# Attention output of a two-layer tower: probabilities times projection first, then the values, with no transposed softmax

## The chip, the cores and the metric

The kernel runs on one core of a Trainium2 chip. The metric is device time in microseconds (us) from start to end of one execution. Engines are called PE (TensorE matmul), PEld (TensorE weight load), DVE (VectorE), ACT (ScalarE), POOL (GpSimd) and SP (SyncE, which issues DMAs).

## What is computed

The program generates tokens for 8 batches of 256 positions by 256 features, and then runs two layers on each: attention, a gated feed-forward part, a second attention-like mixing part, and a second feed-forward part. All is f32. The change touches the first attention alone, which attends over features, not over positions:

```python
h = layernorm(x) * norm_w + norm_b
qkv = h @ qkv_w.T + qkv_b                      # [n, 256 positions c, 3*256]
q, k, v = split(qkv)
w = softmax(einsum('ncq,nck->nqk', q, k/16), axis=2)   # 256 x 256 per batch
a = einsum('nqk,nck->ncq', w, v)
out = a @ proj_w.T + proj_b + x
```

In words, with W for the probabilities (q by k), V for the values (c by k) and P for the transposed projection (q by d): out = (V Wᵀ) P, plus a bias and the input.

## The kernel before, in words

After a preamble (some 97 us: generated tokens, turned weights) each batch is a list of named steps. A step such as "scores" or "decay" is one function per engine that has work in it; every engine runs its own functions strictly in the order of one common list, and semaphores tie them together. An engine that has no function in a step passes over it. There are four lists. FILL starts batches 0 and 1. HALF is written once and unrolled for n = 1 to 4 in a hardware loop and for n = 5 and 6 behind it: six halves, each carrying three batches at once: "mix" steps (second layer's mixing) of batch n, "ff" steps (its tail) of batch n-1 and "next" steps (first layer, with the attention) of batch n+1. DRAIN ends batches 6 and 7 and has no step of the first attention.

Results go to 8 PSUM banks; seven of them are given out in turn to the steps that make a result (table RESULTS), and "skip" entries take a turn without using it. PE waits for `full`/`emptied` semaphores of banks. Per batch the attention does, before the change:

- qk, scores (PE, 2 and 1 banks); DVE row maximum; ACT two exponentials into slot EX, with row sums, which empty the bank of scores;
- vT: PE makes the values feature-major, ACT adds the bias (two ACTIVATEs, L916) into VT;
- probsT (PE): waits for vT and scores to be emptied, four 128x128 transposes of EX (helper line L1516); ACT copies them out into PT (L783);
- attT (PE, L1581): four products of PT with VT;
- DVE's attT: waits for the exponentials, reciprocal of the row sums (L1200), waits for the bank, and scales its two halves from PSUM into AT_ (L1205);
- attn_out (PE, L1532): four products of AT_ with the projection; DVE adds the residual (L1213) and takes moments.

In a half the list reads ..., head_norm, decay, vT, skip0, value, probsT, query, gatedT, attT, mix_out, key, factors, gate, attn_out, apply4, keys, ... Of these DVE has functions in head_norm (ending at L1379), decay (L1287 to L1298), attT, mix_out (L1385, then moments), factors (L1307 to L1311), gate and attn_out. ACT has decay, vT, value, probsT, gatedT, factors (four exponentials, L981 to L985, and a masked copy), gate. The step keys (PE, L1678) waits for DVE's products of the step factors.

A matmul of f32 with 256 columns is two records in the trace (so a group of four products is "x8"); a transpose is one.

Of the kernel before, what the change touches and what calls it, by code (L numbers as in the profile page):

```python
# [30 lines left out]
P = 128  # L31
TT = T // P
# [27 lines left out]
for _n, _o, _i in WEIGHTS:  # L60
# [17 lines left out]
        ("next", "scores"), ("ff", "head_root"), ("ff", "head_norm"), ("mix", "decay"), ("next", "vT"),  # L78
        ("skip", "skip0"), ("mix", "value"), ("next", "probsT"), ("mix", "query"), ("ff", "gatedT"), ("next", "attT"), ("ff", "mix_out"),
        ("mix", "key"), ("mix", "factors"), ("mix", "gate"), ("next", "attn_out"), ("ff", "apply4"), ("mix", "keys"),  # L80
# [6 lines left out]
FILL = [("norm0", 0), ("norm0", 1), ("apply1", 0), ("apply0", 0), ("hT", 0), ("apply1", 1), ("qk", 0),  # L87
        ("scores", 0), ("vT", 0), ("base", 0), ("apply0", 1), ("probsT", 0), ("attT", 0),
        ("attn_out", 0), ("hT", 1), ("apply2", 0), ("xT0", 0), ("ffn_kr", 0), ("ffn_v", 0), ("qk", 1), ("base", 1),
        ("apply3", 0), ("vT", 1), ("xT1", 0), ("scores", 1), ("lowrank", 0), ("probsT", 1), ("mixA", 0), ("attT", 1),  # L90
        ("low", 0), ("mixB", 0), ("decay", 0), ("attn_out", 1), ("key", 0), ("value", 0), ("query", 0), ("factors", 0),
# [13 lines left out]
           "apply0": 0, "apply1": 0, "apply2": 0, "apply3": 0, "apply4": 0, "hT": 1, "qk": 2, "vT": 1, "scores": 1,  # L105
           "probsT": 1, "attT": 1, "attn_out": 1, "xT0": 1, "ffn_kr": 2, "ffn_v": 1, "xT1": 1, "lowrank": 1,
           "mixA": 3, "mixB": 2, "low": 1, "key": 1, "value": 1, "gate": 1, "decay": 2, "query": 1, "factors": 0,
# [42 lines left out]
Y_BANK = 7  # L150
SKIPS = ("skip0", "skip1")
START = {"first": 4, "loop": 0, "tail": 0, "last": 0}
# [90 lines left out]
def mk_vit_tower(nc, t_in, out):  # L243
    kd = nc.dram_tensor("generated_tokens", (B * HI, T, LO), f32, kind="Internal").ap()
    ctx = ExitStack()
    with ctx:
# [54 lines left out]
        def slot(u, s, n=1):  # L301
            return arena[u][:, s * 512:(s + n) * 512]

        def two(u, s):

            return slot(u, s).rearrange("p (a b) -> p a b", a=2)

        H, XN, TN, N0, BASE = 0, 1, 29, 21, 31

        HTs, QK, VT, EX, PT, AT_ = 13, 15, 17, 18, 19, 20  # L310
        XR, XK, RELU, KSQ, TANH, GATED, MID = 22, 23, 24, 25, 26, 27, 28
# [15 lines left out]
        def bank2(b):  # L327
            return banks[b][:, :].rearrange("p (a b) -> p a b", a=2)
# [38 lines left out]
        def at(name, g, k=None):  # L367

            s, n = NAMES[name]
            return s, g * n + (n if k is None else k)  # L370
# [14 lines left out]

        for name, n in [("base_ready", 1), ("h_ready", 1), ("max_ready", 1),
                        ("x_turned", 1), ("xk_ready", 1), ("ksq_ready", 1),
                        ("xm_ready", 1), ("mixed", NMIX),
                        ("tanh_g", 1), ("cs_ready", 1), ("csb_ready", 1), ("cf_ready", 1), ("cb_ready", 1),
                        ("ef_ready", 1), ("eb_ready", 1), ("rf_ready", 1), ("kf_ready", 1),  # L390
                        ("rfm_ready", 1), ("rbm_ready", 1), ("low_copied", 16), ("squared", 1),
                        ("affine_ready", 1),
                        ("gated_ready", 1), ("ve_ready", 1), ("xxx_ready", 1), ("tanh_gate", 3)]:
            product(name, n)
# [379 lines left out]
        def _(act):  # L774
# [130 lines left out]
            def copied(step, dst, k=0):  # L905
                def f(p):
                    b, v = p.result(step, k)
                    copy_out(slot(p.u, dst), b, v)
                return f
# [103 lines left out]
            def gate_up(c):  # L1013
                def f(p):
# [9 lines left out]
                      "vT": lambda p: affine(p, VT, "vT", 0, ACT.Identity, "v_bias"), "scores": scores,  # L1024
                      "probsT": copied("probsT", PT), "xT0": turned, "ffn_kr": ffn_kr,
                      "xT1": transposed("xT1"), "lowrank": lowrank, "low": low, "value": copied("value", VV),
# [8 lines left out]
        def _(dve):  # L1035
# [158 lines left out]

            def attT(p):

                u = p.u
                b, v = p.result("scores")
                dve.wait_ge(emptied[b], v)
                chain_.link(p, vc.reciprocal(ssum[u][:, 2:4], ssum[u][:, 0:2]))  # L1200
                b, v = p.result("attT")
                dve.wait_ge(full[b], v)
                dve.wait_ge(*at("base_ready", p.g))
                for qt in range(FT):
                    last = vc.tensor_scalar(two(u, AT_)[:, qt, :], bank2(b)[:, qt, :], ssum[u][:, 2 + qt:3 + qt],  # L1205
                                            None, ALU.mult)
                last.then_inc(emptied[b], 1)

            def attn_out(p):
                u = p.u  # L1210
                b, v = p.result("attn_out")
                dve.wait_ge(full[b], v)
                vc.tensor_tensor(slot(u, MID), banks[b][:, :], slot(u, BASE), ALU.add).then_inc(emptied[b], 1)  # L1213
                dve.wait_ge(emptied[b], v)
                moments(p, 2, two(u, MID))
# [188 lines left out]
            def down(p):  # L1404
# [4 lines left out]

            run(dve, {"norm0": norm0, "qk": qk, "scores": scores, "attT": attT,  # L1410
                      "attn_out": attn_out, "xT0": xT0, "ffn_v": ffn_v, "xT1": xT1, "mixA": mix("mixA"),
# [8 lines left out]
        def _(pe):  # L1420
# [83 lines left out]
            def wait_emptied(p, step, k=0):  # L1504

                b, v = p.result(step, k)
                pe.wait_ge(emptied[b], v)

            def transposes(p, step, s):

                transposed_to(free_bank(p, step), p, s)
# [24 lines left out]
            def tok(u, s):  # L1536
                return lambda kt, tt: two(u, s)[:, kt, tt * P:(tt + 1) * P]
# [31 lines left out]

            def probsT(p):  # L1570
                wait_emptied(p, "vT")
                wait_emptied(p, "scores")
                transposes(p, "probsT", EX)

            def attT(p):
                u = p.u
                wait_emptied(p, "probsT")
                b = free_bank(p, "attT")
                for qt in range(FT):
                    for kt in range(FT):  # L1580
                        last = mm(bank2(b)[:, qt, :], two(u, PT)[:, kt, qt * P:(qt + 1) * P],  # L1581
                                  two(u, VT)[:, kt, :], start=(kt == 0), stop=(kt == FT - 1))
                last.then_inc(full[b], 1)

            def attn_out(p):
                wait_emptied(p, "attT")
                token_major(free_bank(p, "attn_out"), "proj", tok(p.u, AT_))

# [180 lines left out]
            def down(p):  # L1769
# [3 lines left out]

            run(pe, {"hT": after_norm("hT", 1, N0), "qk": qk, "vT": v_feature, "scores": scores, "probsT": probsT,
                     "attT": attT,
                     "attn_out": attn_out, "xT0": after_norm("xT0", 2, TN), "ffn_kr": ffn_kr, "ffn_v": ffn_v,
# [34 lines left out]
```

## Time and profile before

| what | value |
|---|---|
| median of 3 runs | 631.74 us (631.1 to 636.15) |
| the profiled execution's own time | 630.47 us |
| its span, first to last instruction | 628.7 us |
| busy: PE / PEld / DVE / ACT / POOL | 552.2 / 439.6 / 419.0 / 265.7 / 210.3 us |
| mean granted TensorE clock | 0.954 of full |

Busy time is the time in which an engine had an instruction running. The ends of matmuls are modelled. A row of the timeline gives the start from the span's start, the duration, engine, line, operation, output and inputs with shapes, the number of instructions, and in brackets how long the engine had been idle ahead of it and which instruction ended that.

### The profile page before, as it was taken

What the parts mean: (1) busy time and instruction counts of PE and PEld (TensorE: products, weight loads), DVE (VectorE), ACT (ScalarE), POOL (GpSimd) and SP (SyncE); (2) the same over time, 40 slices, a digit from 0 to 9 for tenths busy, and PEclk for the clock granted to TensorE, in tenths of its full rate; (3) what the DMA queues carried; (4) which work ended last, traced back from release to release, by engine and by line L of the source; (5) the groups of instructions that cost most, each with busy time, mean ns of one, the idle gap of its engine ahead of it and who ended that gap; (6) DMA issues with size and microseconds to landing.
All of it is one profiled execution on the core that took longest, in us unless ns stands there. A gap on an engine that the chain in (4) does not pass through costs nothing.

```text
span 628.7 us, 12375 instructions
## 1 busy us (share of the span) xinstructions
PE 552.2 (88%) x4597; PEld 439.6 (70%) x4597; DVE 419.0 (67%) x931; ACT 265.7 (42%) x593; POOL 210.3 (33%) x298
## 2 busy tenths in 40 slices
PE   4926996489889999999999999999999999985997
PEld 4826973367666787778677768776788687764776
DVE  6897721347659874986598669756965886585642
ACT  2724555123543553455245514552643354214320
POOL 3199602014514522352225222423251342044000
PEclk9957999799879999999999999999999999977999
DMA  8901331010010001000100010000000000000000
GB/s 251 261 1 36 74 66 17 0 18 1 1 18 2 1 2 34 1 2 2 37 2 1 10 26 1 2 1 17 2 1 1 19 1 1 18 1 1 1 18 17
DMA packets 29916, 15.12 MB, mean 24 GB/s; under 512 B 18536, under 2 KB 28448, under 8 KB 29856
## 3 DMA queue, kind: packets, MB, share of 16 engines
q1 hardware_dynamic: 29856, 14.30, 9.0%
q8 instruction: 40, 0.66, 0.4%
q14 instruction: 20, 0.16, 0.1%
HBM read 10.11 MB, written 4.19 MB: 23 GB/s over the span
## 4 chain that ended last, share of the span: by engine, by line
PE 53%; DVE 24%; ACT 8%; POOL 7%; issue 6%; DMA 1%; SPq 0%; DVEq 0%; ACTq 0%; POOLq 0%
PE bank L1524 16%; PE bank L1532 12%; PE bank L1706 5%; PE bank L1516 3%; DVE arena L1268 3%; PE bank L1739 3%; PE bank L1490 3%; ACT arena L887 2%; DVE arena L1295 2%; DVE arena L1287 2%; POOL arena L655 2%; PE bank L1430 2%; POOL arena L725 2%; PE bank L1690 1%; PE bank L1425 1%
## 5 line engine op out<-in xcount | busy, mean ns | idle before, releaser
L1524 PE MATMUL bank<-arena,weightsT 128*128 128x256 f32 x640 | 151.9, 390 | 3.0 <-DVE arena L1225 2.3
L1532 PE MATMUL bank<-weightsT,arena 128*128 128x256 f32 x576 | 135.8, 386 | 7.4 <-DVE arena L1311 4.9
L1524 PEld LDWEIGHTS bank<-arena,weightsT 128*128 128x128 f32 x640 | 120.8, 193 | 27.5 <-issue 7.5
L1532 PEld LDWEIGHTS bank<-weightsT,arena 128*128 128x128 f32 x576 | 109.0, 192 | 27.1 <-issue 8.8
L725 POOL TENSOR_TENSOR arena<-arena,xT 128x512 f32<-128x512 f32 x40 | 46.6, 1190 | 106.9 <-DVE arena L1268 106.9
L1329 DVE COPY_PREDICATED arena<-above,bank 128x256 f32<-128x256 int32 x128 | 46.1, 437 | 33.9 <-ACT arena L1000 33.9
L1000 ACT ACTIVATE arena<-bank 128x256 f32<-128x256 f32 x128 | 38.8, 389 | 35.0 <-PE bank L1706 35.0
L684 POOL TENSOR_SCALAR shift<-meanvar 128x2 f32<-128x2 f32 x24 | 4.6, 192 | 145.9 <-DVE meanvar L1172 145.9
L1490 PE MATMUL bank<-arena 128*64 128x32 f32 x1024 | 35.2, 236 | 19.7 <-POOL arena L655 18.9
L783 ACT ACTIVATE arena<-bank 128x512 f32<-128x512 f32 x56 | 33.5, 600 | 41.1 <-PE bank L1516 15.0
L1516 PE MATMUL bank<-ident,arena 128*128 128x128 f32 x224 | 35.9, 287 | 15.9 <-ACT arena L887 9.1
L1490 PEld LDWEIGHTS bank<-arena 128*64 128x64 f32 x1024 | 34.8, 154 | 20.1 <-issue 20.1
L1516 PEld LDWEIGHTS bank<-ident,arena 128*128 128x128 f32 x224 | 25.3, 143 | 27.5 <-ACT arena L887 10.3
L1706 PE MATMUL bank<-arena 32*128 32x256 f32 x512 | 38.3, 414 | 5.5 <-DVE arena L1329 5.5
L1268 DVE SCALAR_TENSOR_TENSOR arena<-bank,vec,arena 128x256 f32<-128x256 f32 x80 | 33.5, 477 | 8.8 <-POOL arena L725 4.3
L1706 PEld LDWEIGHTS bank<-arena 32*128 32x128 f32 x512 | 24.3, 192 | 14.5 <-issue 12.9
L887 ACT ACTIVATE arena<-arena,shift,rstd 128x256 f32<-128x256 f32 x48 | 26.2, 598 | 16.4 <-POOL shift L687 16.4
L1551 PE MATMUL bank<-weightsT,arena 128*128 128x512 f32 x64 | 29.5, 604 | 1.4 <-ACTq L924 1.3
L655 POOL TENSOR_TENSOR arena<-arena 128x1792 f32<-128x1792 f32 x7 | 25.4, 3636 | 2.8 <-PE bank L1490 2.7
L1408 DVE TENSOR_TENSOR out_sb<-bank,arena 128x512 f32<-128x512 f32 x8 | 5.5, 691 | 29.6 <-PE bank L1532 29.6
L731 POOL TENSOR_TENSOR arena<-arena 128x512 f32<-128x512 f32 x8 | 10.1, 1267 | 41.3 <-DVE arena L1287 41.3
L1017 ACT ACTIVATE arena<-bank 128x512 f32<-128x512 f32 x24 | 14.4, 600 | 22.0 <-PE bank L1524 22.0
(198 smaller groups left out, 942.4 us busy)
## 6 DMA issues: line engine op xcount, KB each, us to landing
generated_tokens<-out_sb SPq DMA_DIRECT2D x16, 128.0 KB, 2.7
tokens_in<-generated_tokens SPq DMA_DIRECT2D x16, 128.0 KB, 2.9
out<-out_sb SPq DMA_DIRECT2D x8, 256.0 KB, 2.1
arena<-in_x SPq DMA_DIRECT2D x2, 512.0 KB, 4.9
arena<-in_L_attn_qkv_w SPq DMA_DIRECT2D x1, 768.0 KB, 7.4
arena<-in_L_ffn_w_gate SPq DMA_DIRECT2D x1, 768.0 KB, 10.3
arena<-in_L_ffn_w_up SPq DMA_DIRECT2D x1, 768.0 KB, 11.9
arena<-in_L_ffn_w_down SPq DMA_DIRECT2D x1, 768.0 KB, 11.6
```

Source lines behind the costliest of these rows:

```text
L655: pl.tensor_tensor(cross[i % 2][:, :, :, 1:HI], cbT[:, 1, :, ts].rearrange("p b t -> p t b").unsqueeze(3) .to_broadcast([P, TC, B, HI - 1] ...
L725: pl.tensor_tensor(two(u, XF + f), two(u, TMP[f % 2]), xT[u][:, :, 1:T + 1], ALU.add)\
L783: ac.activation(dst, banks[b][:, :] if src is None else src, ACT.Copy).then_inc(emptied[b], 1)
L887: last = ac.activation(two(p.u, dst)[:, tt, :], x[:, tt, :], ACT.Identity, bias=shift[k][:, shift_at + tt:shift_at + tt + 1], scale=rstd[k ...
L1000: ac.activation(slot(p.u, AB, 8)[:, k * 256:(k + 1) * 256], banks[b][:, 0:256], ACT.Copy)\
L1268: last = vc.scalar_tensor_tensor(out=two(u, TMP[f % 2])[:, ft, :], in0=bank2(b)[:, ft, :], scalar=vcol(name, ft), in1=two(u, DX)[:, ft, :] ...
L1329: vc.copy_predicated(slot(p.u, AB, 8)[:, k * 256:(k + 1) * 256], above[:, :, :].rearrange("p e i -> p (e i)").bitcast(i32), banks[b][:, 25 ...
L1490: last = mm(banks[b][h * B * HI:(h + 1) * B * HI, t * LO:(t + 1) * LO], part[:, tl].rearrange("p b a -> p (b a)"), qt[:, i * TC + tl, :], ...
L1516: last = nc.tensor.transpose(bank2(b)[:, ft, tt * P:(tt + 1) * P], two(p.u, s)[:, tt, ft * P:(ft + 1) * P], ident[:, :])
L1524: last = mm(bank2(b)[:, ft, :], w(name, kt, c0 + ft * P, P), x[:, kt, :], start=(kt == 0), stop=(kt == FT - 1))
L1532: last = mm(bank2(b)[:, tt, :], x(kt, tt), w(name, kt, 0, D), start=(kt == 0), stop=(kt == kts - 1))
L1706: last = mm(banks[bs[q]][:, x * 256:(x + 1) * 256], two(u, ks_)[rows, ft, jb * P:(jb + 1) * P], slot(u, rs_, 2)[rows, (ft * 2 + jb) * 256: ...
```

## The change

The product is re-associated: out = V (Wᵀ P). The step probsT becomes "probs": no PE and no ACT work, but DVE's reciprocal and two scalings, now from EX in SBUF into slot PR in SBUF, which raise the semaphore probs_ready. The step attT becomes "joined": PE waits for probs_ready and multiplies PR (as it stands, no transpose is needed) with the projection; ACT copies the result out into JOINT. attn_out multiplies VT with JOINT. DVE's wait for base_ready moves to attn_out. The list keeps its order; a "skip2" behind probs takes the turn of the bank that probsT had, in HALF only.

```diff
-        ("skip", "skip0"), ("mix", "value"), ("next", "probsT"), ("mix", "query"), ("ff", "gatedT"), ("next", "attT"), ("ff", "mix_out"),
+        ("skip", "skip0"), ("mix", "value"), ("next", "probs"), ("skip", "skip2"), ("mix", "query"), ("ff", "gatedT"), ("next", "joined"), ("ff", "mix_out"),
...
-        ("scores", 0), ("vT", 0), ("base", 0), ("apply0", 1), ("probsT", 0), ("attT", 0),
+        ("scores", 0), ("vT", 0), ("base", 0), ("apply0", 1), ("probs", 0), ("joined", 0),
...
-        ("apply3", 0), ("vT", 1), ("xT1", 0), ("scores", 1), ("lowrank", 0), ("probsT", 1), ("mixA", 0), ("attT", 1),
+        ("apply3", 0), ("vT", 1), ("xT1", 0), ("scores", 1), ("lowrank", 0), ("probs", 1), ("mixA", 0), ("joined", 1),
...
# ACT
-                      "probsT": copied("probsT", PT), "xT0": turned, "ffn_kr": ffn_kr,
+                      "joined": copied("joined", JOINT), "xT0": turned, "ffn_kr": ffn_kr,
...
# DVE
-            def attT(p):
+            def probs(p):
                 u = p.u
                 b, v = p.result("scores")
                 dve.wait_ge(emptied[b], v)
                 chain_.link(p, vc.reciprocal(ssum[u][:, 2:4], ssum[u][:, 0:2]))
-                b, v = p.result("attT")
+                for qt in range(FT):
+                    last = vc.tensor_scalar(two(u, PR)[:, qt, :], two(u, EX)[:, qt, :], ssum[u][:, 2 + qt:3 + qt],
+                                            None, ALU.mult)
+                last.then_inc(at("probs_ready", p.g)[0], 1)
+
+            def attn_out(p):
+                u = p.u
+                b, v = p.result("attn_out")
                 dve.wait_ge(full[b], v)
                 dve.wait_ge(*at("base_ready", p.g))
-                for qt in range(FT):
-                    last = vc.tensor_scalar(two(u, AT_)[:, qt, :], bank2(b)[:, qt, :], ssum[u][:, 2 + qt:3 + qt],
-                                            None, ALU.mult)
-                last.then_inc(emptied[b], 1)
...
# PE
+            def joined(p):
+                u = p.u
+                pe.wait_ge(*at("probs_ready", p.g))
+                b = free_bank(p, "joined")
+                for kt in range(FT):
+                    for qt in range(FT):
+                        last = mm(bank2(b)[:, kt, :], two(u, PR)[:, qt, kt * P:(kt + 1) * P], w("proj", qt, 0, D),
+                                  start=(qt == 0), stop=(qt == FT - 1))
+                last.then_inc(full[b], 1)
+
+            def attn_out(p):
+                u = p.u
                 wait_emptied(p, "vT")
-                wait_emptied(p, "scores")
-                transposes(p, "probsT", EX)
-
-            def attT(p):
-                u = p.u
-                wait_emptied(p, "probsT")
-                b = free_bank(p, "attT")
-                for qt in range(FT):
+                wait_emptied(p, "joined")
+                b = free_bank(p, "attn_out")
+                for tt in range(TT):
                     for kt in range(FT):
-                        last = mm(bank2(b)[:, qt, :], two(u, PT)[:, kt, qt * P:(qt + 1) * P],
-                                  two(u, VT)[:, kt, :], start=(kt == 0), stop=(kt == FT - 1))
+                        last = mm(bank2(b)[:, tt, :], two(u, VT)[:, kt, tt * P:(tt + 1) * P], two(u, JOINT)[:, kt, :],
+                                  start=(kt == 0), stop=(kt == FT - 1))
                 last.then_inc(full[b], 1)
```

## Rows read from the trace of the kernel before

**Rows 1.** The page: span, PE's busy time, granted clock in 40 slices of the span

```profile
span 628.7 us, 12375 instructions
PE 552.2 (88%) x4597; PEld 439.6 (70%) x4597; DVE 419.0 (67%) x931; ACT 265.7 (42%) x593; POOL 210.3 (33%) x298
PEclk9957999799879999999999999999999999977999
```

**Rows 2.** Busy by stretch, one half: length, PE, PEld, DVE, ACT, POOL, then clock

```profile
186.40:246.80 60.40, 58.71 (x400) 46.15 (x400) 44.29 (x103) 26.45 (x63) 20.28 (x30) 1.00 0.04 9
```

**Rows 3.** Waits of PE, 186 to 548 us: us in total, times, longest

```profile
PE bank L1516 <- ACT arena L916: 3.9, 6, 0.8
```

**Rows 4.** Timeline of one half (n = 3), all engines, 322.3 to 334 us

```profile
324.16 0.60 PE L1516 MATMUL bank<-ident,arena 128*128 128x128 f32 x4
324.49 1.60 PEld L1581 LDWEIGHTS bank<-arena 128*128 128x128 f32 x8
324.96 1.73 DVE L1295 TENSOR_SCALAR arena<-arena 128x256 f32<-128x256 f32 x2
325.00 1.27 POOL L731 TENSOR_TENSOR arena<-arena 128x512 f32<-128x512 f32 x1 [5.96 <-DVE arena L1287]
326.32 1.89 PE L1532 MATMUL bank<-weightsT,arena 128*128 128x256 f32 x8
327.06 0.61 DVE L1295 TENSOR_SCALAR arena<-arena 128x256 f32<-128x256 f32 x2
327.18 0.63 ACT L981 ACTIVATE arena<-arena 128x512 f32<-128x512 f32 x1 [1.78 <-DVE arena L1298]
328.04 0.16 DVE L1200 RECIPROCAL ssum<-ssum 128x2 f32<-128x2 f32 x1
328.42 0.88 DVE L1205 TENSOR_SCALAR arena<-bank,ssum 128x256 f32<-128x256 f32 x2 [0.21 <-DVE ssum L1200]
329.21 0.68 DVE L1385 TENSOR_TENSOR arena<-bank,arena 128x512 f32<-128x512 f32 x1
332.87 0.68 DVE L1311 TENSOR_TENSOR arena<-bank,arena 128x512 f32<-128x512 f32 x1
333.62 0.42 PEld L1678 LDWEIGHTS bank<-ident,arena 128*128 128x128 f32 x4 [0.63 <-issue]
```

**Rows 5.** The same steps in the first half and in the last (timelines)

```profile
202.63 1.60 PEld L1581 LDWEIGHTS bank<-arena 128*128 128x128 f32 x8
206.16 0.16 DVE L1200 RECIPROCAL ssum<-ssum 128x2 f32<-128x2 f32 x1
...
504.56 1.60 PEld L1581 LDWEIGHTS bank<-arena 128*128 128x128 f32 x8
507.97 0.16 DVE L1200 RECIPROCAL ssum<-ssum 128x2 f32<-128x2 f32 x1
513.29 0.42 PEld L1678 LDWEIGHTS bank<-ident,arena 128*128 128x128 f32 x4 [0.23 <-issue]
```

**Rows 6.** Timeline of FILL, batch 0, 107 to 117 us

```profile
108.10 0.17 DVE L1200 RECIPROCAL ssum<-ssum 128x2 f32<-128x2 f32 x1 [1.09 <-ACT arena L931]
109.66 0.60 ACT L783 ACTIVATE arena<-bank 128x512 f32<-128x512 f32 x1
110.31 3.26 PE L1581 MATMUL bank<-arena 128*128 128x256 f32 x8 [0.80 <-ACT arena L783]
114.60 1.99 PE L1532 MATMUL bank<-weightsT,arena 128*128 128x256 f32 x8 [1.03 <-DVE arena L1205]
```

**Rows 7.** DRAIN: PE by stretch (length, busy, granted clock), and two timeline rows

```profile
570.00:575.00 5.00, 4.45 (x12) 0.50 0.00 0
551.80:558.00 6.20, 6.20 (x24) 0.50 0.00 0
551.75 1.12 PE L1639 MATMUL bank<-arena,decay_w 128*64 128x128 f32 x8 [2.26 <-POOL arena L725]
569.85 3.75 PE L1532 MATMUL bank<-weightsT,arena 128*128 128x256 f32 x8 [4.90 <-DVE arena L1311]
```

More of the change, by code:

```diff
@@ L105 @@
            "apply0": 0, "apply1": 0, "apply2": 0, "apply3": 0, "apply4": 0, "hT": 1, "qk": 2, "vT": 1, "scores": 1,
-           "probsT": 1, "attT": 1, "attn_out": 1, "xT0": 1, "ffn_kr": 2, "ffn_v": 1, "xT1": 1, "lowrank": 1,
+           "probs": 0, "joined": 1, "attn_out": 1, "xT0": 1, "ffn_kr": 2, "ffn_v": 1, "xT1": 1, "lowrank": 1,
            "mixA": 3, "mixB": 2, "low": 1, "key": 1, "value": 1, "gate": 1, "decay": 2, "query": 1, "factors": 0,
@@ L150 @@
 Y_BANK = 7
-SKIPS = ("skip0", "skip1")
+SKIPS = ("skip0", "skip1", "skip2")
 START = {"first": 4, "loop": 0, "tail": 0, "last": 0}
@@ L308, in mk_vit_tower @@
         H, XN, TN, N0, BASE = 0, 1, 29, 21, 31
-        HTs, QK, VT, EX, PT, AT_ = 13, 15, 17, 18, 19, 20
+        HTs, QK, VT, EX, PR, JOINT = 13, 15, 17, 18, 19, 20
         XR, XK, RELU, KSQ, TANH, GATED, MID = 22, 23, 24, 25, 26, 27, 28
@@ L384, in mk_vit_tower @@
         normed = [sem(f"normed{u}") for u in range(2 * STREAMS)]
-        for name, n in [("base_ready", 1), ("h_ready", 1), ("max_ready", 1),
+        for name, n in [("base_ready", 1), ("h_ready", 1), ("max_ready", 1), ("probs_ready", 1),
                         ("x_turned", 1), ("xk_ready", 1), ("ksq_ready", 1),
@@ L1200, in attT @@
                 chain_.link(p, vc.reciprocal(ssum[u][:, 2:4], ssum[u][:, 0:2]))
-                b, v = p.result("attT")
-                dve.wait_ge(full[b], v)
-                dve.wait_ge(*at("base_ready", p.g))
                 for qt in range(FT):
-                    last = vc.tensor_scalar(two(u, AT_)[:, qt, :], bank2(b)[:, qt, :], ssum[u][:, 2 + qt:3 + qt],
+                    last = vc.tensor_scalar(two(u, PR)[:, qt, :], two(u, EX)[:, qt, :], ssum[u][:, 2 + qt:3 + qt],
                                             None, ALU.mult)
-                last.then_inc(emptied[b], 1)
+                last.then_inc(at("probs_ready", p.g)[0], 1)
             def attn_out(p):
@@ L1212, in attn_out @@
                 dve.wait_ge(full[b], v)
+                dve.wait_ge(*at("base_ready", p.g))
                 vc.tensor_tensor(slot(u, MID), banks[b][:, :], slot(u, BASE), ALU.add).then_inc(emptied[b], 1)
@@ L1408, in down @@
                 vc.tensor_tensor(out_sb[p.u][:, :, :], bank2(b), two(p.u, HF), ALU.add).then_inc(emptied[b], 1)
-            run(dve, {"norm0": norm0, "qk": qk, "scores": scores, "attT": attT,
+            run(dve, {"norm0": norm0, "qk": qk, "scores": scores, "probs": probs,
                       "attn_out": attn_out, "xT0": xT0, "ffn_v": ffn_v, "xT1": xT1, "mixA": mix("mixA"),
@@ L1568, in scores @@
                 last.then_inc(full[b], 1)
-            def probsT(p):
-                wait_emptied(p, "vT")
-                wait_emptied(p, "scores")
-                transposes(p, "probsT", EX)
-            def attT(p):
-                u = p.u
-                wait_emptied(p, "probsT")
-                b = free_bank(p, "attT")
-                for qt in range(FT):
-                    for kt in range(FT):
-                        last = mm(bank2(b)[:, qt, :], two(u, PT)[:, kt, qt * P:(qt + 1) * P],
-                                  two(u, VT)[:, kt, :], start=(kt == 0), stop=(kt == FT - 1))
+            def joined(p):
+                u = p.u
+                pe.wait_ge(*at("probs_ready", p.g))
[4 more added lines that the diff above has]
+                                  start=(qt == 0), stop=(qt == FT - 1))
                 last.then_inc(full[b], 1)
             def attn_out(p):
-                wait_emptied(p, "attT")
-                token_major(free_bank(p, "attn_out"), "proj", tok(p.u, AT_))
+                u = p.u
+                wait_emptied(p, "vT")
+                wait_emptied(p, "joined")
+                b = free_bank(p, "attn_out")
+                for tt in range(TT):
+                    for kt in range(FT):
+                        last = mm(bank2(b)[:, tt, :], two(u, VT)[:, kt, tt * P:(tt + 1) * P], two(u, JOINT)[:, kt, :],
+                                  start=(kt == 0), stop=(kt == FT - 1))
+                last.then_inc(full[b], 1)
             def ffn_kr(p):
@@ L1772, in down @@
                             lambda kt, tt: two(p.u, HM + kt // 2)[:, kt % 2, tt * P:(tt + 1) * P], kts=HT)
-            run(pe, {"hT": after_norm("hT", 1, N0), "qk": qk, "vT": v_feature, "scores": scores, "probsT": probsT,
-                     "attT": attT,
+            run(pe, {"hT": after_norm("hT", 1, N0), "qk": qk, "vT": v_feature, "scores": scores, "joined": joined,
                      "attn_out": attn_out, "xT0": after_norm("xT0", 2, TN), "ffn_kr": ffn_kr, "ffn_v": ffn_v,
```

## The prediction

> **What bounds the kernel now.** I read the page first. PE is busy 88% of the span and the clock is granted nearly in full except near both ends [rows 1]. Busy time by stretch then shows what kind of bound it is: in one half of the list, 60.40 us long, PE has 58.71 us of work, all at full clock, while DVE has 44.29 and the others less [rows 2]. So between 186 and 548 us PE sets the pace, and it leaves at most 60.40 - 58.71 = 1.7 us a half in which anything could be regained. The list of PE's waits over that stretch has as its largest entry 3.9 us in six waits, PE's transposes of probsT waiting for ACT's values (L916) [rows 3]; this wait goes with the change.
>
> The chance of a gain is therefore what the change takes from PE, and the danger is any new wait of PE, because an in-order engine with 97% of its time taken cannot give a wait back. The next view is therefore the timeline around the moved steps, with one question: when will DVE, which is now to come before PE and not after it, have its result?
>
> **The change part by part.**
>
> *Removed from PE:* four transposes a batch. A group of the same kind starts at 324.16 and the next group's weights begin at 324.49, and four transposes take 0.60 us including the tail of the last one [rows 4]; four records overlap, so what PE gets back is between 0.33 and 0.60, about 0.45 us. The two groups of products stay: joined has the shape of attn_out before, attn_out that of attT, 1.89 us each for eight records. ACT loses one copy of 0.60 us and gains one of the same shape. If PE's own queue still decided, this would be the whole change: 6 x 0.45 us, and with it up to the 3.9 us of waits [rows 3].
>
> *DVE's scalings:* before, two from PSUM in 0.88 us behind the reciprocal; after, two from SBUF to SBUF with a scalar. The nearest row has that very shape (L1295, f32, 128x256): 0.61 us for two [rows 4]. The same row earlier took 1.73 us for two, while POOL's addition ran from 325.00 to 326.27 [rows 4]. At the place of probs POOL has nothing between 326.27 and the moments of mix_out, which come after. So I take 0.61; the other end is 1.73, that is 1.1 us more a half. The Trainium skill (GPSIMD Engine Reference, 1. Specifications) says that GpSimd shares its SBUF interfaces with VectorE and contends with it when VectorE runs in a two-port mode; the slow pair agrees, and if POOL were awake at probs the sum would be 6 x 1.1 = 7 us higher.
>
> *The new wait, and what stands behind it.* DVE's functions run in list order. Its probs stands in the list behind its decay, exactly where its attT stood: nothing of DVE lies between the two places. So DVE will start the reciprocal when it did before, at 328.04 in the half shown. But PE began attT at 324.49, 3.55 us earlier: then the scaling came after PE's product, now it must come ahead of it [rows 4]. The distance is nearly the same in all six halves: 3.53 in the first, 3.41 in the last [rows 5]; the six are 3.53, 3.41, 3.55, 3.43, 3.42, 3.41 and sum to 20.75 us. To each comes what DVE needs from the start of the reciprocal to the end of the scalings: 0.38 us to the first scaling (328.04 to 328.42), 0.61 for the two, and 0.05 to reach PE, 1.04 in all. So joined starts 20.75/6 + 1.04 = 4.5 us later than attT did. That PE reaches the place 0.45 us sooner, or 1.1 with the wait of rows 3, only makes it stand longer: those gains disappear into the wait.
>
> Queued on PE behind joined are mix_out, key, gate and attn_out. What waits for them: DVE's addition of mix_out (L1385). Before, PE's products for it ended at 326.32 + 1.89 = 328.21 and DVE came 1.0 us later, at 329.21 [rows 4]; now DVE waits for PE and is 4.6 - 1.0 = 3.6 us late, and with it its products of the step factors, the last of which (L1311) ended at 333.55 and let PE start keys at 333.62, after 0.63 us of idling [rows 4]. PE will reach keys 4.5 us late and find these products about 3.6 us late: the idle time ahead of keys closes. It was 0.63 here and 0.23 in the last half [rows 5]; over the six it was 0.62, 0.41, 0.63, 0.41, 0.24, 0.23, together 2.5 us. Nothing else is given back, since almost nothing else was idle. Sum at full clock: 6 x 4.5 - 2.5 = 24.5 us. In ACT's queue the copy of joined now stands ahead of the exponentials of factors, which began at 327.18 [rows 4]: the copy can end only at about 329.1 + 2.1 + 0.6 = 331.8, so the four exponentials of 0.6 us end near 334. DVE's first factor was needed 1.9 us behind its addition of mix_out, which will be at 332.8, so at 334.7: hidden, at no cost, with some 0.7 us of cover for the last of them and rather more for the first pair. If that cover were gone it would cost up to 0.5 us a half.
>
> *The clock.* PE will idle some 5 us in each half. The steady stretch has no such gap. The nearest row is in DRAIN: after 4.90 us of idling the eight records of mix_out took 3.75 instead of 1.89 us, and from 570 to 575 PE worked 4.45 us at a granted clock of 0.50 [rows 7], the lower of the two levels, 1.2 instead of 2.4 GHz. Half of that work time is loss, 2.2 us for the event. The bounds: nothing, if the clock holds; 3.1 us if PE works through a stretch such as 551.80 to 558.00, 6.20 us of uninterrupted work at 0.50 behind a gap of only 2.26 us [rows 7], of which half is loss. I take 2.2 us, from the row with a gap of nearly the same length: 6 x 2.2 = 13.2 us. The products that run at the lower clock (joined, mix_out) are in line with all that follows, so the loss is not covered. The Trainium skill (TensorE: Matmul & The Clock Gate, HAM oscillation) describes a wait that returns in every turn of a loop and makes the clock drop anew in every turn; the rows of DRAIN agree with the drop, and without that rule the forecast would be the rival "clock holds" below.
>
> *FILL.* For batch 0 nothing else covers the chain, and it gets shorter by one visit to PE. Before: reciprocal at 108.10, transposes, copy at 109.66, attT at 110.31 for 3.26 us (clock partly low), attn_out at 114.60 [rows 6]. After: reciprocal, two scalings, joined at about 109.1, for 1.99 to 3.26 us, copy 0.6 plus 0.15 of hand-over, attn_out at 111.9 to 113.1. Gain 1.5 to 2.7 us; I take 2.0. For batch 1 the transposes stood ahead of a wait for ACT, and DVE does its scaling in an idle time: nothing, at best 1 us.
>
> *Sum.* 630.47 (the profiled execution itself) + 24.5 + 13.2 - 2.0 = 666.2. The median of the runs is 1.3 us above the profiled one, so the same sum on it gives 667.5; I say 667.
>
> **The rivals.**
>
> *The clock holds.* The wait comes as above, but the clock isn't lowered: 630.5 + 24.5 - 2.0 = 653. For it: the steady stretch shows full clock throughout and the wait is short against 55 us of dense work. Against: both gaps of rows 7, one only half as long, are followed by 0.50.
>
> *The clock stays low longer.* At 3.1 us an event, with POOL or ACT adding up to 0.5 us a half: 630.5 + 24.5 + 18.6 + 3 - 2 = 675.
>
> *Part is given back.* At most the 1.7 us a half of all idling, 0.4 of which is already counted: 667 - 6 x 1.3 = 659. It needs every later wait of PE to vanish; they are waits for engines that are themselves late by 3.6 us or more.
>
> *The other side: PE is not made to wait.* Then the transposes (6 x 0.45), the waits for the values (3.9) and FILL (2.0 to 2.7) are gained: 630.5 - 9 = 621.5. It is decided by one thing: whether DVE finishes probs by the time at which PE comes to joined, for which it would have to begin its reciprocal 4.5 us sooner. Nothing in the change removes work from DVE ahead of that point, and DVE's time from the yT step on does not depend on probsT. The same mechanism half way, DVE 4 us sooner, would give no change.
>
> **How the numbers follow.** Chances: forecast 0.62; clock holds 0.17; low longer 0.12; partly given back 0.04; PE not made to wait 0.03, no change 0.02. The predicted time is the first one's. The range runs from 651 (clock holds, FILL at its best) to 676 (low longer) and leaves out about 1 in 10. About 1% (6.3 us) is what a measurement of this kernel can tell from no change: faster 0.03, same 0.02, slower 0.95.
>
> **What would show it.** In the profile after: an idle gap of 4.5 to 5.5 us on PE ahead of joined in six halves, ended by DVE's second scaling; DVE's reciprocal at the same distance from the start of its half as before; these scalings at about 0.35 us each; PE at 0.50 of its clock behind the gap; DVE's addition of mix_out waiting for PE; halves of 66 to 67 us instead of 60; attn_out of batch 0 near 112. I am wrong if the gap is short, if it is there and the clock stays at 1.00 (then the size is off by 13 us), or if PE's idling elsewhere shrinks by more than 0.5 us a half.

## The result, and the profile after

The changed kernel takes 667.38 us (median of 4 runs, 665.57 to 670.02) against 633.75 us for the one before in the same comparison (4 runs, 631.1 to 636.15): 1.0535 times as long, 95% interval 1.0467 to 1.0603. The profiled execution took 665.57 us, its span 663.8.

The page answers to rows 1: PE has 32 instructions less, 8 us more busy time (the clock), and the granted clock dips where it was full before.

```profile
span 663.8 us, 12311 instructions
PE 560.1 (84%) x4565; PEld 443.8 (67%) x4565; DVE 418.3 (63%) x931; ACT 265.9 (40%) x593; POOL 210.3 (32%) x298
...
PEclk9957998799897999799979998999799979977999
```

The list of PE's waits over the six halves (us in total, times, longest) answers to rows 3. PE's wait for ACT's L916 is gone. In its place stand six waits of 4.45 us for DVE's second scaling (L1202), and a second one that I had not priced: gatedT, to which PE now comes without the transposes ahead of it, waits for head_norm (L1377).

```profile
PE bank L1574 <- DVE arena L1202: 26.7, 6, 4.5
PE bank L1514 <- DVE arena L1377: 4.7, 6, 1.2
PE bank L1514 <- issue: 1.2, 1, 1.2
```

The timeline of the half n = 3 answers to rows 4. L1574 is joined, L1585 is attn_out.

```profile
334.37 0.65 PE L1514 MATMUL bank<-ident,arena 128*128 128x128 f32 x4 [1.18 <-DVE arena L1377]
...
338.54 0.16 DVE L1200 RECIPROCAL ssum<-ssum 128x2 f32<-128x2 f32 x1
338.73 0.62 DVE L1202 TENSOR_SCALAR arena<-arena,ssum 128x256 f32<-128x256 f32 x2
339.47 3.06 PEld L1574 LDWEIGHTS bank<-weightsT,arena 128*128 128x128 f32 x8 [4.69 <-issue]
339.48 3.77 PE L1574 MATMUL bank<-weightsT,arena 128*128 128x256 f32 x8 [4.46 <-DVE arena L1202]
...
343.05 2.30 PE L1530 MATMUL bank<-weightsT,arena 128*128 128x256 f32 x8
...
345.34 0.62 ACT L985 ACTIVATE arena<-arena 128x512 f32<-128x512 f32 x1
345.38 0.69 DVE L1383 TENSOR_TENSOR arena<-bank,arena 128x512 f32<-128x512 f32 x1 [6.04 <-PE bank L1530]
...
347.31 0.69 DVE L1305 TENSOR_TENSOR arena<-bank,arena 128x512 f32<-128x512 f32 x1
...
350.15 0.58 PEld L1678 LDWEIGHTS bank<-ident,arena 128*128 128x128 f32 x4
```

And the granted clock of PE from 339.4 to 343.2 us (length, PE busy, clock):

```profile
339.40:343.20 3.80, 3.72 (x9) 0.50 0.00 0
```

To be seen: the gap ends with DVE's scaling; behind it the clock is at 0.50; eight records of joined take 3.77 us and those of mix_out 2.30 instead of 1.89; DVE, which came 1.0 us after PE's mix_out before, now waits 6.04 us for it; ahead of keys (L1678) no idle time is left (0.63 in rows 4).

All that follows is read from two lengths: from the first weight load of attT or joined to that of keys (six of them, PE's dense part behind the new wait), and from keys to the next attT or joined (five of them, the rest of a half with the wait in it).

| kernel | joined to keys, sum of six, us | keys to next joined, sum of five, us | median, us |
|---|---|---|---|
| before | 53.55 | 257.11 | 633.0 |
| changed | 64.16 | 278.86 | 667.4 |
| e1, only the wait | 58.94 | 276.03 | 670.8 |
| e2, probs ahead of decay | 51.50 | 256.92 | 629.5 |
| e3, idle time filled | 55.30 | 280.58 | 659.3 |
| e6, filled, same banks | 51.16 | 278.77 | 653.9 |
| e9, filled by half | 58.89 | 280.53 | 660.7 |

The lengths come from one profiled execution of each kernel, the medians from all of its executions. The medians of before in the comparisons below lie between 632.6 and 633.1.

### The profile page after: what moved, and what is told of

Same layout as the page of the kernel before. It is cut to its first block, busy times and chain, and to the rows that moved or that the text cites. A ratio compares the mean times of both kernels' runs of the same rounds, so it can differ in the third digit from the quotient of the medians.

```text
span 663.8 us, 12311 instructions
## 1 busy us (share of the span) xinstructions
PE 560.1 (84%) x4565; PEld 443.8 (67%) x4565; DVE 418.3 (63%) x931; ACT 265.9 (40%) x593; POOL 210.3 (32%) x298
## 4 chain that ended last, share of the span: by engine, by line
PE 57%; DVE 20%; issue 10%; POOL 7%; ACT 5%; DMA 1%; SPq 0%; DVEq 0%; POOLq 0%; ACTq 0%
PE bank L1522 17%; PE bank L1530 14%; PE bank L1706 5%; PE bank L1574 4%; DVE arena L1266 3%; PE bank L1488 3%; PE bank L1514 2%; DVE arena L1293 2%; PE bank L1739 2%; PE bank L1585 2%; DVE arena L1285 2%; PE bank L1423 2%; POOL arena L655 2%; PE bank L1428 2%; POOL arena L725 1%
## 5 line engine op out<-in xcount | busy, mean ns | idle before, releaser
L1530 PE MATMUL bank<-weightsT,arena 128*128 128x256 f32 x512 | 124.6, 393 | 6.4 <-DVE arena L1309 4.9
L1530 PEld LDWEIGHTS bank<-weightsT,arena 128*128 128x128 f32 x512 | 100.1, 198 | 25.3 <-issue 8.8
L783 ACT ACTIVATE arena<-bank 128x512 f32<-128x512 f32 x56 | 33.2, 602 | 92.1 <-PE bank L1574 49.9
L1574 PE MATMUL bank<-weightsT,arena 128*128 128x256 f32 x64 | 26.4, 582 | 27.9 <-DVE arena L1202 27.9
L1514 PE MATMUL bank<-ident,arena 128*128 128x128 f32 x192 | 30.9, 288 | 14.1 <-ACT arena L887 6.0
L1706 PE MATMUL bank<-arena 32*128 32x256 f32 x512 | 36.7, 400 | 5.5 <-DVE arena L1327 5.5
L1574 PEld LDWEIGHTS bank<-weightsT,arena 128*128 128x128 f32 x64 | 18.0, 295 | 33.6 <-issue 19.1
L1266 DVE SCALAR_TENSOR_TENSOR arena<-bank,vec,arena 128x256 f32<-128x256 f32 x80 | 33.5, 477 | 7.7 <-POOL arena L725 4.4
L1514 PEld LDWEIGHTS bank<-ident,arena 128*128 128x128 f32 x192 | 21.5, 144 | 23.1 <-issue 11.6
L1549 PE MATMUL bank<-weightsT,arena 128*128 128x512 f32 x64 | 31.7, 641 | 1.3 <-ACTq L924 1.2
L1383 DVE TENSOR_TENSOR arena<-bank,arena 128x512 f32<-128x512 f32 x8 | 5.5, 692 | 40.4 <-PE bank L1530 40.4
```

What stands on the lines that cost most here:

```text
L783: ac.activation(dst, banks[b][:, :] if src is None else src, ACT.Copy).then_inc(emptied[b], 1)
L1266: last = vc.scalar_tensor_tensor(out=two(u, TMP[f % 2])[:, ft, :], in0=bank2(b)[:, ft, :], scalar=vcol(name, ft), in1=two(u, DX)[:, ft, :] ...
L1514: last = nc.tensor.transpose(bank2(b)[:, ft, tt * P:(tt + 1) * P], two(p.u, s)[:, tt, ft * P:(ft + 1) * P], ident[:, :])
L1530: last = mm(bank2(b)[:, tt, :], x(kt, tt), w(name, kt, 0, D), start=(kt == 0), stop=(kt == kts - 1))
L1574: last = mm(bank2(b)[:, kt, :], two(u, PR)[:, qt, kt * P:(kt + 1) * P], w("proj", qt, 0, D), start=(qt == 0), stop=(qt == FT - 1))
L1706: last = mm(banks[bs[q]][:, x * 256:(x + 1) * 256], two(u, ks_)[rows, ft, jb * P:(jb + 1) * P], slot(u, rs_, 2)[rows, (ft * 2 + jb) * 256: ...
```

## Experiments

**e1: the kernel before with the wait alone.**

```diff
 # DVE's attT, behind the reciprocal
+                dve.sem_inc(at("root_ready", p.g)[0], 1)
 # PE's attT
                 wait_emptied(p, "probsT")
+                pe.wait_ge(*at("root_ready", p.g))
```

Expected: 

> The kernel before with one added wait and no change of any product: PE starts attT only when DVE has finished the reciprocal of the row sums. Theory (the wait on DVE makes the loss): attT starts 3.46 us (mean distance of the six halves) + 0.16 + 0.1 = 3.7 us late in each of six halves, 2.5 us of idling ahead of keys closes, and about 2 us a half go to the lower clock; in FILL the second batch adds some 2 us, since there DVE does the reciprocal behind the mixing. 22.2 - 2.5 + 12 + 2 = 34 us, so 660 to 668 us. Rival (the loss is in the new form of the products or in the scaling from SBUF): 631 to 635 us, as before. Rival (wait counts, but the clock doesn't fall): about 653 us.

Measured: 670.79 us, ratio 1.0588 (1.0511 to 1.0666). No product, no operand and no bank is different from before, and most of the loss is there. Half n = 3 of its timeline (L1583 is attT):

```profile
345.19 0.16 DVE L1200 RECIPROCAL ssum<-ssum 128x2 f32<-128x2 f32 x1
...
345.64 1.99 PE L1583 MATMUL bank<-arena 128*128 128x256 f32 x8 [3.74 <-DVEq L1201]
```

The gap is 3.46 to 3.74 us in the six halves. Behind five of them the clock was lower (0.83 to 0.85 from attT to keys); behind the one shown, which is the longest, it was not. The stretches of n = 3 and of the first half (length, PE busy, clock):

```profile
345.60:354.20 8.60, 8.56 (x40) 1.00 0.00 0
213.70:223.90 10.20, 10.18 (x39) 0.83 0.00 0
```

By the two lengths of the table the six halves lose 22.7 us to the wait and 5.4 us from joined to keys, 28 us; those of the changed kernel lose 26.1 and 10.6, 37 us. The difference is 0.6 us of wait a half, which is about the length of DVE's two scalings, and the clock. The rest of e1's loss is in FILL, and the changed kernel does not have it: the same wait struck batch 1 there, where PE stood 3.37 us and then ran at the lower clock:

```profile
151.25 3.75 PE L1583 MATMUL bank<-arena 128*128 128x256 f32 x8 [3.37 <-issue]
```

so that keys of batch 0 began 5.2 us later, counted from batch 0's reciprocal, than before (57.7 against 52.5 us), where I had put 2 us. The median is 3 us above the top of what I expected. The profiled execution is inside that range, with 665.86 us at a mean clock of 0.941; the other three took 669.5 to 673.4 us at 0.929 to 0.931, and where they lost the rest was not traced.

**e2: the changed kernel with probs ahead of decay in the list.**

```diff
-        ("next", "scores"), ("ff", "head_root"), ("ff", "head_norm"), ("mix", "decay"), ("next", "vT"),
-        ("skip", "skip0"), ("mix", "value"), ("next", "probs"), ("skip", "skip2"), ("mix", "query"), ...
+        ("next", "scores"), ("ff", "head_root"), ("ff", "head_norm"), ("next", "probs"), ("mix", "decay"), ("next", "vT"),
+        ("skip", "skip0"), ("mix", "value"), ("skip", "skip2"), ("mix", "query"), ...
```

Expected: 

> The changed kernel with one step moved in the list: DVE does its two scalings ahead of its decay instead of behind it; nothing else differs. Theory (it is the place in DVE's queue): probs is done some 1.1 us behind head_norm, about 0.4 us after PE comes for it, so the gap ahead of joined is 0.3 to 0.7 us instead of 4.46, the clock stays full, and the time is that of the kernel before less FILL's gain of 1 to 2 us, plus 0 to 3 us: 628 to 634 us. Rival (the new form itself costs): stays above 655 us. Rival (DVE's decay, now 1.1 us later, becomes the late one and ACT's exponentials make factors wait): 635 to 642 us.

Measured: 629.5 us, ratio 0.9944 (0.9909 to 0.9979). One entry of a list, with no instruction added or taken away, takes back 38 us. Half n = 3 of its timeline:

```profile
321.95 0.43 DVE L1377 TENSOR_SCALAR arena<-arena 128x512 f32<-128x512 f32 x1
322.29 0.16 DVE L1200 RECIPROCAL ssum<-ssum 128x2 f32<-128x2 f32 x1
...
322.51 0.65 PE L1514 MATMUL bank<-ident,arena 128*128 128x128 f32 x4 [1.18 <-DVE arena L1377]
323.23 1.59 PEld L1574 LDWEIGHTS bank<-weightsT,arena 128*128 128x128 f32 x8 [0.31 <-issue]
...
331.12 0.68 DVE L1309 TENSOR_TENSOR arena<-bank,arena 128x512 f32<-128x512 f32 x1
```

DVE does the same work, only in another order, and comes to the end of factors (L1309, 331.80) when PE comes to keys (331.86).

**e3: PE's idle time filled with work of no use.** Nine products (18 records) into a bank that is given out for them and that nobody reads; they stand as a step of their own ahead of joined.

```diff
-        ... ("next", "probs"), ("skip", "skip2"), ("mix", "query"), ("ff", "gatedT"), ("next", "joined"), ...
+        ... ("next", "probs"), ("mix", "query"), ("ff", "gatedT"), ("next", "warm"), ("next", "joined"), ...
+            def warm(p):
+                b = free_bank(p, "warm")
+                for i in range(9):
+                    last = mm(bank2(b)[:, 0, :], w("proj", 0, 0, P), w("proj", 1, 0, D), start=True, stop=True)
+                last.then_inc(full[b], 1)
...
```

Expected: 

> The changed kernel with nine products of no use (18 records, 3.8 us, into a bank that nobody reads) put on PE ahead of the wait for probs in the six halves. It takes away PE's idling but not the wait: joined starts when it did. Theory (part of the loss is the lower clock behind the idling): granted clock 1.00 through joined and mix_out, those two groups back to 1.73 us each, 1.4 to 2.8 us a half less, 667 - 12 = 655 us (652 to 659). Rival (clock costs nothing here, the slow groups are covered by others): 666 to 669 us.

Measured: 659.26 us, ratio 1.0385 (1.0311 to 1.0459): a gain of 8 us, not 12, at the very end of the range (652 to 659). The trace shows why it is less: the clock is full, but attn_out waits about 0.5 us a half (the six lengths are 9.2 us, not 8.5). The new turn of a bank had shifted the others, and attn_out had got the bank of query, which DVE empties late in factors.

**e6: the same, with no bank moved.** The nine products use the turn that skip2 left unused, and stand inside joined, ahead of its wait.

```diff
-        ... ("next", "probs"), ("skip", "skip2"), ...
+        ... ("next", "probs"), ("next", "warm"), ...
             def joined(p):
+                if p.seg != "first":
+                    c, v = p.result("warm")
+                    pe.wait_ge(emptied[c], v - 1)
+                    for i in range(9):
+                        last = mm(bank2(c)[:, 0, :], w("proj", 0, 0, P), w("proj", 1, 0, D), start=True, stop=True)
+                    last.then_inc(full[c], 1)
+                    pe.wait_ge(full[c], v)
+                    pe.sem_inc(emptied[c], 1)
                 pe.wait_ge(*at("probs_ready", p.g))
```

Expected: 

> The nine useless products again, but in the bank whose turn stood unused behind probs, so that no other step changes its bank. In e3 the extra turn gave attn_out the bank of query, for which it waited some 0.5 us a half (3 us in all). Theory (the rest is the clock's): the six stretches from joined to keys sum to 52 us, against 64.2 in the changed kernel and 55.3 in e3; 654 to 657 us. Rival (e3's smaller gain was all that the clock costs, the bank is innocent): 658 to 660 us.

Measured: 653.94 us, ratio 1.0331 (1.0271 to 1.0391). Busy time by stretch (length, PE busy, granted clock), joined to keys in two halves, first of the changed kernel and then of e6:

```profile
205.20:216.40 11.20, 11.11 (x39) 0.75 0.00 0
271.90:282.20 10.30, 10.22 (x39) 0.82 0.00 0
```

```profile
204.00:212.60 8.60, 8.54 (x40) 1.00 0.00 0
268.00:276.60 8.60, 8.52 (x40) 1.00 0.01 2
```

The wait is the same in both (278.86 and 278.77 us from keys to joined); only PE's idling is gone, and with it 64.16 - 51.16 = 13.0 us. The medians differ by 13.4. This is the price of the clock by itself in these two traces; the remaining 653.9 - 629.5 = 24 us between e6 and e2 are the price of the wait.

**e9: half of the filling.** Four useless products instead of nine, so a gap of 2.73 us is left in place of 4.46.

```diff
-                    for i in range(9):
+                    for i in range(4):
```

Expected: 

> As e6, but with four useless products instead of nine, so that PE still idles some 2.6 us ahead of joined in each half, about as long as the gaps of 2.16 to 2.26 us elsewhere in the trace that are followed by the lower clock. Theory (such a gap is enough here too): from joined to keys 9.5 to 11 us a half, as in the changed kernel, 660 to 667 us. Rival (between long dense stretches a gap of this size does not lower the clock): 8.53 us a half as in e6, 653 to 655 us.

Measured: 660.73 us, ratio 1.0426 (1.0408 to 1.0443). Both theories are right, each in some halves. The stretches of the last five halves:

```profile
274.40:282.90 8.50, 8.50 (x39) 1.00 0.01 2
341.80:351.80 10.00, 10.00 (x39) 0.84 0.00 0
407.40:415.80 8.40, 8.40 (x39) 1.00 0.00 0
471.30:481.40 10.10, 10.10 (x39) 0.83 0.00 0
536.80:548.30 11.50, 11.49 (x39) 0.73 0.00 0
```

The gap is 2.72 to 2.74 us every time; behind four of the six (the first is not shown, 9.96 us) the clock was lower and behind two it was not. The count is that of the profiled execution, which with 667.12 us at a mean clock of 0.938 was the longest of five; the other four took 659.3 to 660.8 us at 0.951, and how many of their halves had the lower clock is not known.

**e4: ACT's copy of joined moved behind its part of factors.**

```diff
-        ("mix", "key"), ("mix", "factors"), ("mix", "gate"), ("next", "attn_out"), ...
+        ("mix", "key"), ("mix", "factors"), ("next", "joint_out"), ("mix", "gate"), ("next", "attn_out"), ...
-                      "joined": copied("joined", JOINT), ...
+                      "joint_out": copied("joined", JOINT), ...
```

Expected: 

> The changed kernel with ACT's copy of joined moved behind its part of factors, so that the four exponentials don't queue behind the wait for joined. Theory (that queueing is covered by DVE's wait for mix_out): 665 to 669 us, as the changed kernel; the exponentials run about 5 us earlier and DVE's products of factors start no sooner. Rival (the exponentials hold DVE up): 0.5 us or more a half less, 664 us or below.

Measured: 676.94 us, ratio 1.0691 (1.0607 to 1.0775), which neither theory had. The question that it was made for is answered in the trace all the same: the exponentials ran before joined, and DVE's first product still came 1.92 us behind its addition of mix_out (1.93 in the changed kernel), so their queueing behind joined costs nothing. But ACT's part of factors ends with a masked copy (L988) that waits for DVE, and my edit put joined's copy behind it as well:

```profile
350.74 0.69 DVE L1305 TENSOR_TENSOR arena<-bank,arena 128x512 f32<-128x512 f32 x1
351.47 1.33 ACT L988 ACTIVATE arena<-arena,parity 128x512 f32<-128x512 f32 x2 [8.06 <-DVE arena L1305]
352.71 0.57 ACT L783 ACTIVATE arena<-bank 128x512 f32<-128x512 f32 x1
353.34 1.99 PE L1585 MATMUL bank<-arena 128*128 128x256 f32 x8 [1.10 <-ACT arena L783]
```

attn_out waits for it, 1 us of idling in each half, 6.2 us in all. The six stretches from joined to keys grew by 10.5 us (74.66 against 64.16); of the rest 2.8 us are the clock's, which took 16.1 us in these stretches and 13.3 in those of the changed kernel (length times what the mean granted clock lacks to 1).

**e5 and e7: other orders.** e5 has probs ahead of head_norm, joined ahead of gatedT and key ahead of mix_out; e7 is e2 with key ahead of gatedT.

```diff
 # e5, against the changed kernel
-        ... ("ff", "head_root"), ("ff", "head_norm"), ...
+        ... ("ff", "head_root"), ("next", "probs"), ("ff", "head_norm"), ...
-        ... ("mix", "query"), ("ff", "gatedT"), ("next", "joined"), ("ff", "mix_out"),
-        ("mix", "key"), ("mix", "factors"), ...
+        ... ("mix", "query"), ("next", "joined"), ("ff", "gatedT"), ("mix", "key"), ("ff", "mix_out"),
+        ("mix", "factors"), ...
 # e7, against e2
-        ... ("mix", "query"), ("ff", "gatedT"), ("next", "joined"), ("ff", "mix_out"),
-        ("mix", "key"), ("mix", "factors"), ...
+        ... ("mix", "query"), ("mix", "key"), ("ff", "gatedT"), ("next", "joined"), ("ff", "mix_out"),
+        ("mix", "factors"), ...
```

Expected of e5: 

> The changed kernel with the order: probs ahead of head_norm on DVE; on PE joined ahead of gatedT, and key between gatedT and mix_out. Theory (PE only pays where DVE's result comes later than PE): probs is ready before PE wants joined, but head_norm and decay are 1 us later, so gatedT waits 0.6 us instead; DVE's addition of mix_out starts when it did. 627 to 632 us. Rival (any move of probs inside DVE's busy stretch costs its 1 us a half somewhere): 633 to 637 us.

Expected of e7: 

> e2 (probs ahead of decay) with PE's step key moved ahead of gatedT, where PE stood waiting for head_norm (4.7 us in six halves) and then some 0.3 us for probs. Theory (these waits are PE's and would be filled): PE gains up to 1.5 us a half there, but comes to keys that much sooner and finds DVE's products no sooner than 0 to 0.2 us before, so nearly all goes over into a wait ahead of keys: 627 to 630 us, no more than 2 us under e2. Rival (PE's waits there are the bound): 620 to 623 us.

Measured: e5 629.74 us, ratio 0.9947 (0.9913 to 0.9982), as expected in time, but not in the wait: gatedT waits 0.2 us, once. e7 632.39 us, ratio 0.9973 (0.9934 to 1.0012), 2.4 us above its range. In the traces the five halves from keys to keys take 300.3 us in e7 and 299.8 in e2, so this excess is not in the halves; it is ahead of the first one (100.8 us from batch 0's reciprocal to the first half's keys, 98.4 in e2), in FILL, which e7 has as e2 has it. From 160 to 186 us the granted clock was 0.80 in e7's trace and 0.93 in e2's; why is open. e7 has no wait for head_norm left; PE's waits, in e7 and then in e5, have moved to keys, which waits for DVE's last product of factors:

```profile
PE bank L1678 <- DVE arena L1309: 6.5, 6, 1.5
```

```profile
PE bank L1678 <- DVE arena L1309: 5.9, 6, 1.0
```

From yT to keys DVE sets the pace, whatever stands first on PE. The same stretch, from DVE's reduction of yT to its last product of factors, in before and then in e2 (n = 3; length, busy PE, PEld, DVE, ACT, POOL, clock):

```profile
308.54:333.55 25.01, 24.02 (x124) 17.79 (x124) 23.03 (x54) 9.32 (x23) 8.71 (x11) 1.00 0.01 2
307.07:331.80 24.73, 23.48 (x120) 17.50 (x120) 22.78 (x54) 9.31 (x23) 8.71 (x11) 1.00 0.00 1
```

DVE's pauses in it are short ones behind its own instructions and one of 0.51 us for POOL (L1268, L1266 in e2), none for PE. PE's work is 0.54 us less in e2, DVE's 0.25, and the stretch is 0.28 us shorter. Over the six halves its mean is 24.79 us in before, 24.47 in e2 and e5, 24.53 in e7.

**e8: the new form in FILL only.** HALF as before; FILL, with its banks, as in the change. Both sets of steps are kept, and attn_out asks in which list it is.

```diff
 # PE's attn_out, against the changed kernel
+                if p.seg != "first":
+                    wait_emptied(p, "attT")
+                    token_major(free_bank(p, "attn_out"), "proj", tok(u, JOINT))
+                    return
                 wait_emptied(p, "vT")
```

Expected: 

> The new form in FILL only (batches 0 and 1); the six halves as in the kernel before, with transposes. Theory (FILL gains 1.5 to 2.7 us for batch 0, at most 1 for batch 1): 629 to 632 us, that is 1 to 3 us under the kernel before, with the time from batch 0's reciprocal to its step keys 1.5 to 2.9 us shorter than 52.5 us. Rival (FILL's chain is longer elsewhere, nothing is gained): 633 us and 52.5 us.

Measured: 630.1 us, ratio 0.9951 (0.9919 to 0.9982), 2.5 us under before. Its own trace holds batch 0's reciprocal to keys in 49.8 us instead of 52.5, but with the reciprocal 1.7 us later than in before (109.79 against 108.10), so keys of batch 0 is 1.0 us sooner. Since e2 is at 629.5 with the new form everywhere, the new form gains nothing in the halves that the medians can show. (Five halves, keys to keys, are 299.8 us in e2's trace and 301.5 in that of before, 0.35 us a half.) e6's trace starts FILL exactly as before does, the reciprocal at 108.10 in both, and lets the chain be compared with rows 6 (L1582 is joined, L1593 attn_out):

```profile
108.97 1.99 PE L1582 MATMUL bank<-weightsT,arena 128*128 128x256 f32 x8 [1.17 <-DVE arena L1202]
111.00 0.60 ACT L783 ACTIVATE arena<-bank 128x512 f32<-128x512 f32 x1 [1.24 <-PE bank L1582]
111.70 1.97 PE L1593 MATMUL bank<-arena 128*128 128x256 f32 x8 [0.73 <-issue]
```

attn_out starts at 111.70 against 114.60, 2.9 us sooner; at keys of batch 0, 1.5 us of it are left (159.12 against 160.61). Of the 2.9 us 1.3 are the clock's: attT took 3.26 us in rows 6, and 1.99 in e1's trace, which has the old form and the full clock there. In e1 the reciprocal starts at 111.17 and attn_out (L1533) 5.17 us later:

```profile
116.34 1.99 PE L1533 MATMUL bank<-weightsT,arena 128*128 128x256 f32 x8 [0.97 <-DVE arena L1206]
```

In the new form it is 3.60 us later, in e6 and in the changed kernel (114.79 behind 111.19), so the shorter chain by itself is worth 1.6 us.

## Why the prediction held, and the step that failed

*Where the time goes.* The wait came where it was placed and for the reason given: nothing of DVE stands between the old and the new place, so DVE kept its time and PE lost its lead. DVE's reciprocal came 19.6 us behind the start of yT's reduction in the half n = 3, before 19.5. e1 shows that the wait by itself makes such a loss (28 of the 37 us in the halves, the rest being the two scalings ahead of joined and the clock), e2 that without the wait no loss is left.

*Its size.* The forecast had joined 4.5 us late a half and, ahead of keys, 2.5 us of idling closed. Keys to joined grew by 278.86 - 257.11 = 21.75 us in five halves, 4.35 a half, and joined to keys shrank at full clock from 53.55 to 51.16 (e6), 2.4 us. For six halves that is 26.1 - 2.4 = 23.7 us; the sum had 24.5.

*The clock.* 13.2 us forecast, from one event of DRAIN; 13.0 by e6's trace. The price of a single event is scattered, though: the six lengths were 11.21, 10.30, 10.68, 10.03, 11.44 and 10.50 us against 8.53 at full clock, a loss of 1.5 to 2.9 us each. I had one row and took its value for the mean; that the two agree to 0.2 us is luck. e4, with the same six gaps, lost 2.8 us more to it. The Trainium skill (TensorE: Matmul & The Clock Gate, HAM oscillation) tells of a wait that makes the clock drop in each turn of a loop; here it dropped in all six behind 4.46 us, and not in every turn behind the shorter gaps of e1 (five of six) and e9 (four of six).

*The covers.* ACT's exponentials ended at 345.96 and DVE wanted the first product at 347.31, at the lower clock; e4 confirms that they hold nobody up. The scalings ran in 0.62 us for two, as the row of the same shape said, with POOL idle.

*FILL.* 2.0 us forecast. At attn_out of batch 0 it was 2.9 in e6's trace (111.70), a little beyond the 1.5 to 2.7 of the forecast, whose best case was 111.9; at full clock on both sides it is 1.6. At keys of batch 0 it is 1.5 in e6, and e8 puts the gain at 2.5 us with an interval from 1 to 5 (0.9982 to 0.9919). Single traces can't tell it better: e2 and e7 do the same in FILL and differ by 2.4 us there. The changed kernel's own trace has attn_out at 114.79 and not near 112, because its reciprocal came 3.1 us later than before's; it came as late in e1 (111.17), which has the old form, so the change did not do this. That the total of the profiled execution (665.57 us) met the sum (666.2) so closely is therefore in part luck: the later start makes up for a FILL that was quicker behind it than forecast (94.1 us from the reciprocal to the first joined, with 4.5 us of new wait in them, against 94.5).

*What was wrong, and did not weigh.* The rival "PE is not made to wait" was priced at 621.5 us. e2, e5 and e7 all but fulfil its condition (at most 0.3 us of waiting for probs) and take 629.5 to 632.4. The step that failed is the assumption behind it, that PE alone sets the pace and so each microsecond taken from PE is gained. It came from busy time over whole halves [rows 2]: 58.71 of 60.40 us. Inside a half there are two parts. From yT to keys DVE has 23.0 us of work in 24.8 and does not wait for PE (but for 0.14 us, once, in the first half of before), and PE is as dense there only because the list had filled it well; work taken from PE in that part turns into waits for head_norm (4.7 us in six halves in e2) or for factors (6.5 in e7). The transposes and the wait for L916 stood in that part. Priced at 6.6 us for the six halves, they gave 0.35 us a half, 2.1 us in all, which is what DVE's stretch got shorter (0.3 us a half). The rows that would have told it were the ones that I used for another end: keys waiting for L1311 [rows 4].

## What to carry to other kernels

When a step moves from behind to ahead of another engine's work, ask not how much work it saves but when its producer gets to it in its own in-order queue: a lead of 3.5 us that cost nothing before became 4.4 us of waiting in every turn. A gap that recurs in a loop of dense matmuls should be charged twice, once for its length and once for the clock behind it (here 4.35 + 2.2 us), the second as a range and not as one value. If an order is at fault, the cure is in the order: moving the producer ahead of an unrelated step in its queue cost nothing and gave back all.

## What the runs showed of the hardware that was not expected

A gap on PE of the same length, in the same place of the same loop, lowers the clock in some turns and not in others: behind 2.73 us in four of six (e9), behind 3.46 to 3.74 us in five of six, the longest being the exception (e1), behind 4.46 us in six of six (the changed kernel), behind some 1.0 us ahead of keys in none of the halves of e5 (0.95 to 1.04). And work that has no use can pay: 18 matmul records a half, put into an unavoidable gap, took the time from 667.4 to 653.9 us, 2% of it, by nothing but the clock of what came after.
